# Four chained attentions on one core: image values through the output projection, the last text heads in the next slot, and a rearranged filling

### What is the reference?

```
q = heads(x @ W_q);  k_t, v_t = heads(text @ W_k), heads(text @ W_v)
probs_t = softmax(q k_t * scale);  text_out = probs_t v_t
k_ip, v_ip = heads(ip @ W_k_ip), heads(ip @ W_v_ip)
qsem = l2norm(probs_t @ text)
fused = q k_ip * scale + 0.5 * (qsem . l2norm(ip))
probs_ip = softmax(fused) * spatial_mask
out = (text_out + probs_ip v_ip) @ W_out + b_out + x
```

### What was edited?

- Image values: `image_sum` and the loads of `v_ip` go. `VIP` projects the image rows of two batches repeated per head, VectorE masks them to each head's own channels (`vbT`), `VW` multiplies that with the output weights, `WT` transposes the image weights, and `OUT` of layer 0 adds one product per half.
- `text_product`, `square_norm` and `copy_text` of the last four heads of slot 3 run in the first steps of slot 4 instead of after slot 3; two banks come free six steps later.
- Filling: the constants, `wv0` and the inputs of batches 2 and 3 are loaded after the first stacked queries have landed. The queries of slot 2 move from the filling to step 2 of slot 0, the keys of slot 3 from step 2 to step 12 of slot 0. After each pair of score units ahead of slot 0 TensorE does three 512-column bfloat16 products of zeros.
- `AT` goes from step 16 to 8 or 9, `OUT` from 18 to 16, `Q` from 19 to 18 in text slots.

```diff
-    return (s - 1, H + h - 4) if s >= 1 and s - 1 not in (B - 1, SLOTS - 1) else None
+    return (s - 1, H + h - 4) if 1 <= s < SLOTS else None
...
-    "before": dict(K=[1], Q=[5], NORM=[7], VIP=[7]),
-    "first": dict(K=[2], V=[11], M=[4, 13], Q=[18]),
-    "text": dict(FULL=[0], PT=[4], K=[2], LATE=[3, 5], SEM=[6], SEMT=[8], V=[11], M=[13], AT=[16], OUT=[18],
-                 EARLY=[16, 19], Q=[19]),
...
+    "before": dict(K=[1], Q=[], NORM=[3]),
+    "first": dict(K=[12], VW=[8, 14], VIP=[6, 10], V=[11], M=[4, 13], Q=[2, 18]),
+    "text": dict(FULL=[0], PT=[4], K=[2], LATE=[3, 5], SEM=[6], SEMT=[8], V=[11], M=[13], AT=[8], WT=[14], OUT=[16],
+                 EARLY=[16, 19], Q=[18]),
...
-        keys["Q"] = [("Q", ahead)]
+        keys["Q"] = [("Q", x) for x in {-1: [], 0: [2, 3]}.get(s, [ahead])]
...
+    return [5] if 0 <= s * H + h < B * H + FREED else [5, 6]
...
+    return [2, 3, 4] if s < 0 else [2, 3] if s * H + h < B * H + FREED else [2, 3, 7]
...
+                    if more is not None:
+                        ins = mm(out[0:HALF, half * cols:(half + 1) * cols], more[0][:, half * HALF:(half + 1) * HALF],
+                                 more[1], start=False, stop=True)
...
+                    ins = project(out, wo[:, l], attnT[:], S, [part], (vw[:, b], wT[:]) if l == 0 else None)
...
+                    for half in range(2):
+                        for e in range(2):
+                            keys = ip_keys[:, e, 2 * NIP0 * s:2 * NIP0 * (s + 1)].rearrange("p (b n) -> p b n", b=2)
+                            ins = mm(out[0:HALF, 2 * half * HALF:2 * (half + 1) * HALF],
+                                     wv[0][:, 1, e, half * HALF:(half + 1) * HALF],
+                                     keys.unsqueeze(2).broadcast_to([P, 2, H, NIP0]), start=(e == 0), stop=(e == 1))
+                elif kind == "VW":
...
+                    for i in range(2):
+                        for half in range(2):
+                            ins = mm(out[0:HALF, i * C:(i + 1) * C], vbT[:, half, i, :], wo[:, 0, half, :],
+                                     start=(half == 0), stop=(half == 1))
+                elif kind == "WT":
+                    pe.wait_ge(weights_ready, s + 1)
+                    out = begin(key)
+                    for qt in range(QT):
+                        ins = nc.tensor.transpose(out[0:HALF, qt * P:(qt + 1) * P],
+                                                  fused[:, 0, qt].rearrange("p h n -> p (h n)"), ident[:])
...
+            def zeros_product(dt):
+
+                zeros = probs[:, 0].rearrange("p c q -> p (c q)").bitcast(dt)
+                mm(bank[0][:], zeros[:, 0:P], zeros[:, 0:512], start=True, stop=True)
+
...
+                    if s < 0 and units:
+
+                        for _ in range(3):
+                            zeros_product(BF16)
...
-                if s == B - 1:
-                    for h in quad_heads(QUADS - 1):
-                        text_product(s, h)
...
                     if (s, h) == (-2, 5):
+
+                        act.wait_ge(q_loaded[0], 32)
+                        for name, dst in (("segmask", segmask), ("ident", ident), ("identb", identb),
+                                              ("spatial", spatial), ("bo", bo), ("ipmask", ipmask)):
+                            act.dma_start(dst[:], t[name]).then_inc(loaded_const, 16)
+                        act.dma_start(wv[0][:], t["wv0"]).then_inc(loaded_w[0], 16)
                         for b in range(2, B):
                             load_ctx(act, b)
                             load_x(act, b)
...
-            def image_sum(s, stage):
...
-                link(tt(ipprod[:, 0:2], ipprod[:, 0:2], ipprod[:, 2:4], ALU.add))
-                link(tt(ipprod[:, 0], ipprod[:, 0], ipprod[:, 1], ALU.add))
-                ins = tt(attn[:, qt], ipprod[:, 0], attn[:, qt], ALU.add)
```

More of the change, by code:

```diff
@@ L51 @@
 COPIES = {"K": [slice(0, 3), slice(3, 5), slice(5, 6)], "Q": [slice(1, 6, 2), slice(0, 5, 4), slice(2, 3)]}
-CONSTANTS = 5
+CONSTANTS = 6
 ROWS = NPROD * D
@@ L159 @@
     "filling": dict(K=[1], Q=[3], V=[13], M=[16]),
-    "before": dict(K=[1], Q=[5], NORM=[7], VIP=[7]),
-    "first": dict(K=[2], V=[11], M=[4, 13], Q=[18]),
-    "text": dict(FULL=[0], PT=[4], K=[2], LATE=[3, 5], SEM=[6], SEMT=[8], V=[11], M=[13], AT=[16], OUT=[18],
-                 EARLY=[16, 19], Q=[19]),
-    "after text": dict(FULL=[0], PT=[4], K=[1], LATE=[2, 3], SEM=[6], SEMT=[7], V=[11], M=[14], AT=[16], OUT=[18],
-                       EARLY=[17, 18], Q=[19]),
+    "before": dict(K=[1], Q=[], NORM=[3]),
+    "first": dict(K=[12], VW=[8, 14], VIP=[6, 10], V=[11], M=[4, 13], Q=[2, 18]),
+    "text": dict(FULL=[0], PT=[4], K=[2], LATE=[3, 5], SEM=[6], SEMT=[8], V=[11], M=[13], AT=[8], WT=[14], OUT=[16],
+                 EARLY=[16, 19], Q=[18]),
+    "after text": dict(FULL=[0], PT=[4], K=[1], LATE=[2, 3], SEM=[6], SEMT=[7], V=[11], M=[14], AT=[9], WT=[14], OUT=[16],
+                       EARLY=[17, 18], Q=[18]),
     "steered": dict(FULL=[0], PT=[4], K=[1], LATE=[4, 4], SEM=[5], SEMT=[6], V=[14, 18], M=[13], AT=[7], OUT=[10],
@@ L222, in hops @@
         keys["AT"] = [("AT", last)]
+        if layer(last) == 0:
+            keys["WT"] = [("WT", last)]
         keys["OUT"] = [("OUT", last)]
@@ L225, in hops @@
         keys["NORM"] = [("NORM", 0)]
-        keys["VIP"] = [("VIP", 0)]
+    if s == 0:
+        keys["VW"] = [("VW", 0), ("VW", 1)]
+        keys["VIP"] = [("VIP", 0), ("VIP", 1)]
     if following is not None:
@@ L246 @@
 IMAGE_DVE = [(4, 1), (5, 0), (7, 0), (7, 1), (8, 0), (8, 1), (9, 0), (11, 0), (11, 1), (12, 0), (12, 1)]
-IP_ROOT, IP_EXP, IP_SUMS = 6, 10, 13
+IP_ROOT, IP_EXP = 6, 10
 FIRST, LAST = -3, SLOTS
@@ L256, in hops_at, with hop_banks, score_banks @@
     return hops(s)[step % H] if FIRST <= s <= LAST else []
[L259 to L266, removed]
+FREED = 6
+def hop_banks(s, h):
+    return [5] if 0 <= s * H + h < B * H + FREED else [5, 6]
+def score_banks(s, h):
+    return [2, 3, 4] if s < 0 else [2, 3] if s * H + h < B * H + FREED else [2, 3, 7]
 POOL_HEADS = 2
@@ L287, in __init__ @@
         for s in range(FIRST, LAST + 1):
-            for pos in hops(s):
+            for h, pos in enumerate(hops(s)):
                 for key in pos:
-                    bank = hop_banks(s)[n % len(hop_banks(s))]
+                    bank = hop_banks(s, h)[n % len(hop_banks(s, h))]
                     self.hop[key] = (n, bank, used[bank])
@@ L303, in __init__ @@
                 for unit in score_units(s, h):
-                    banks = score_banks(s)
+                    banks = score_banks(s, h)
                     bank = banks[n % len(banks)]
@@ L396, in program @@
         ipn = sb("ipn", [P, 3, B, NIP0])
-        v_ip = sb("v_ip", [P, 2, NIP0, C])
+        vw = sb("vw", [HALF, B, C])
+        vbT = sb("vbT", [HALF, 2, 2, HALF])
+        ipmask = sb("ipmask", [HALF, 2, HALF])
+        wT = sb("wT", [HALF, S])
         ip_keys = sb("ip_keys", [P, 2, B * NIP0])
@@ L402, in program @@
         fsum = sb("fsum", [P, 2, QT, H])
-        ipprod = sb("ipprod", [P, NIP0, C])
-        ip_values = ipprod[0:B * NIP0, 0, :]
         qfull = sb("qfull", [HALF, 2, S])
@@ L414, in program @@
         semk = sb("semk", [P, 3, KT * S])
-        ip_dram = nc.dram_tensor("ip_dram", [B, NIP0 * C], F32).ap()
         k_dram = nc.dram_tensor("k_dram", [SLOTS, NPROD, HALF * 2 * T], BF16).ap()
@@ L647, in _ @@
                 if s == 0:
+                    queries_to_stack(2)
                     maxima_to_stack(0, 1)
@@ L659, in _ @@
                     maxima_to_stack(s + 1, 0)
[L660 to L670, removed]
                 if s >= 1 and layer(s - 1) == NL - 1:
@@ L675, in _ @@
                     sp.dma_start(t["out"][:, :, b * S:(b + 1) * S], xT[:, :, b * S:(b + 1) * S]).then_inc(out_stored, 16)
-                if -1 <= s and s + 3 < SLOTS:
+                if 0 <= s and s + 3 < SLOTS:
                     queries_to_stack(s + 3)
@@ L797, in text_product, with project @@
                     ins.then_inc(y_full, 1)
-            def project(out, w, src, cols, halves):
+            def project(out, w, src, cols, halves, more=None):
                 for half in halves:
@@ L803, in project @@
                         ins = mm(out[0:HALF, half * cols:(half + 1) * cols], w[:, k, half * HALF:(half + 1) * HALF],
-                                 src[:, k, :], start=(k == 0), stop=(k == 1))
+                                 src[:, k, :], start=(k == 0), stop=(k == 1 and more is None))
+                    if more is not None:
+                        ins = mm(out[0:HALF, half * cols:(half + 1) * cols], more[0][:, half * HALF:(half + 1) * HALF],
+                                 more[1], start=False, stop=True)
                 return ins
@@ L840, in long_hop @@
                         begin(key)
-                    ins = project(out, wo[:, l], attnT[:], S, [part])
+                    if l == 0:
```

(63 more changed lines are left out.)

2 lines of the change are left out of this document (removed).

### What did one profiled run look like?

One profiled execution on the slowest core, in us unless ns is written; L12 is line 12 of the kernel. 1 busy time (PEld: TensorE's weight loads), 2 busy tenths in 40 slices (PEclk: granted clock), 3 DMA queues, 4 the chain that ended last, 5 costly groups with the idle time before them and its releaser, 6 DMA issues.

```text
span 657.5 us, 12240 instructions
## 1 busy us (share of the span) xinstructions
PE 553.0 (84%) x4064; PEld 364.6 (55%) x4064; DVE 389.2 (59%) x1586; ACT 383.5 (58%) x958; POOL 179.4 (27%) x291
## 2 busy tenths in 40 slices
PE   8267999899999999986586878888998899898885
PEld 4144676576667667673344445445655565564552
DVE  1366655453554355428627899987867867767121
ACT  2124565674676567647526777786656756556561
POOL 6101001122104110414535475741411211202021
PEclk9565999999999999996857999899989999999998
DMA  5965723600540140004004142423533514310000
GB/s 148 220 109 152 165 66 62 146 26 25 164 103 18 40 96 1 8 16 109 9 0 112 18 107 40 105 71 78 119 73 68 132 52 93 76 28 1 25 12 10
DMA packets 61569, 47.70 MB, mean 73 GB/s; under 512 B 4329, under 2 KB 59369, under 8 KB 61509
## 3 DMA queue, kind: packets, MB, share of 16 engines
q1 hardware_dynamic: 59077, 44.95, 29.6%
q10 hardware_dynamic: 2432, 1.99, 1.0%
HBM read 29.29 MB, written 17.62 MB: 71 GB/s over the span
## 4 chain that ended last, share of the span: by engine, by line
PE 58%; DVE 19%; ACT 10%; issue 5%; POOL 4%; DMA 3%; SPq 0%; DVEq 0%; POOLq 0%; ACTq 0%
PE bank L795 20%; PE bank L771 8%; PE bank L803 8%; DVE negmax L1222 7%; PE bank L728 5%; PE bank L821 4%; PE bank L851 4%; ACT probs L1003 4%; PE bank L712 3%; DVE bank L1249 2%; DVE rest L1350 2%; DMA qstack<-q_dram 2%; DVE bank L1237 2%; PE bank L893 1%; ACT qsplit L983 1%
## 5 line engine op out<-in xcount | busy, mean ns | idle before, releaser
L1222 DVE TENSOR_REDUCE negmax<-bank 128x2 f32<-128x154 f32 (+5 forms) x640 | 202.1, 368 | 23.8 <-PE bank L712 23.4
L1003 ACT ACTIVATE probs<-bank 128x512 f32<-128x512 f32 x280 | 153.7, 596 | 50.7 <-PE bank L728 31.6
L795 PE MATMUL bank<-early_late,probs 128*128 128x269 f32 x640 | 166.6, 403 | 7.9 <-DVE parts_out L1260 7.5
L795 PEld LDWEIGHTS bank<-early_late,probs 128*128 128x128 f32 x640 | 116.8, 191 | 43.1 <-DVE parts_out L1260 15.0
L1036 ACT ACTIVATE bank<-bank 128x256 f32<-128x256 f32 x160 | 59.3, 371 | 74.0 <-PE bank L795 73.2
L728 PE MATMUL bank<-qstack,kstack 54*128 54x256 bf16 (+1 forms) x640 | 65.2, 282 | 38.8 <-ACT probs L1003 15.1
L712 PE MATMUL bank<-kstack,qstack 48*128 48x256 bf16 x640 | 67.3, 287 | 17.5 <-DMA qstack<-q_dram 11.1
L728 PEld LDWEIGHTS bank<-qstack,kstack 54*128 54x128 bf16 (+1 forms) x640 | 20.1, 94 | 90.4 <-ACT probs L1003 49.5
L1533 POOL TENSOR_TENSOR steered<-steered,semk 128x512 f32<-128x512 f32 x40 | 51.3, 1283 | 61.1 <-ACT steered L983 61.0
L1260 DVE COPY parts_out<-bank 128x13 f32<-128x13 f32 x160 | 24.5, 167 | 65.0 <-ACT bank L1036 64.4
L1511 POOL TENSOR_TENSOR early_late<-vals_wide,colscale 128x26 f32<-128x26 f32 x80 | 17.0, 235 | 156.7 <-PE bank L795 155.8
(11 more groups left out here) (113 smaller groups left out, 695.7 us busy)
## 6 DMA issues: line engine op xcount, KB each, us to landing
kstack<-k_dram SPq DMA_DIRECT2D x32, 240.0 KB
qstack<-q_dram SPq DMA_DIRECT2D x32, 240.0 KB, 4.8
k_dram<-ksplit SPq DMA_DIRECT2D x16, 240.0 KB, 3.6
q_dram<-qsplit SPq DMA_DIRECT2D x16, 240.0 KB, 2.4
k_dram<-ksplit SPq DMA_DIRECT2D x16, 160.0 KB, 2.7
q_dram<-qsplit SPq DMA_DIRECT2D x16, 160.0 KB, 2.0
early_late<-in_text SPq DMA_DIRECT2D x4, 512.0 KB
early_late<-in_text SPq DMA_DIRECT2D x4, 496.0 KB
```

The lines of the kernel that those rows point to most:

```text
L795: ins = mm(out[:, 0:E + COLS], probs[:, n % 8, c, qt * P:(qt + 1) * P], text[:, batch(s) % 2, n % RING, c, 0:E + COLS], start=(c == 0), st ...
L1003: nc.scalar.activation(probs[:, n % 8].rearrange("p c q -> p (c q)"), source, ACT.Exp, scale=SCALE).then_inc(probs_ready, 1)
L1222: return nc.vector.tensor_reduce(dst[:, :, g:z], src[:, :, lo:hi].rearrange("p s (g k) -> p s g k", g=z - g), AX.X, ALU.max, negate=True)
```

### What were the times without the change?

| | |
|---|---|
| time, median of 3 (lowest to highest) | 660.51 us (658.1 to 661.05) |
| profiled execution's own time / its span | 659.42 us / 657.5 us |
| TensorE (PE) busy | 553.0 us, 84% |
| VectorE (DVE) / ScalarE (ACT) / GpSimd (POOL) busy | 389.2 / 383.5 / 179.4 us |
| chain that ended last, by engine | PE 58%, DVE 19%, ACT 10%, issue 5%, POOL 4%, DMA 3% |
| mean granted clock of TensorE | 0.92 |
| median landing of `qstack<-q_dram` | 4.8 us |

### What was expected?

The prediction took a chain through one engine after the other to bound the filling, and TensorE the text stage. It summed 660.5 - 12 + 5 - 13 to about 641 us and predicted 642, 8 times in 10 between 630 and 655.

### Faster or slower?

Slower: a run takes 0.6% more time than it did.

The changed kernel takes 664.82 us against 661.55 us (medians of nine runs each): ratio 1.006, 95% interval 1.0032 to 1.0088. It is slightly slower; 642 us had been forecast. Ratios here are estimated from the fast runs of both kernels, and so are not exactly the quotient of the two medians (1.005). The profiled executions have spans of 662.9 and 657.5 us; slot times come from these and from the profiled execution of each later kernel, one for each.

A forecast was written before the change was run, and what follows sets the result against it.

The forecast's parts named there:

- Filling, 12 us less forecast: Up to about 62 us: earlier queries, projections moved out and products of zeros together save 12 us.
- the 4 us for the first stacked queries: In the filling: holding the bulk loads back gives back about 4 us of the first stacked queries' 8.71 us.
- The fourth keys and the queries of slot 2: In the filling: moving these projections, at half clock on the chain, out of it gives about 6 us.
- Text stage, 5 us more forecast: In the text slots: 13 us of added TensorE work, less 8 us from GpSimd's sums, nets 5 us more.
- the 8 us in return: In the text stage: GpSimd's sums leave the path ahead of the output, some 2.6 us a slot, three times.
- The last heads, 6 us less forecast: End of the text stage: 6.63 us alone on TensorE should nearly vanish in the next slot's gaps.
- The sums in slot 4, 7 us less forecast: Slot after the text: sums from 321.39 to 329.77 us stop holding up output and queries; replacing transpose costs about 1.5 us.
- The strongest way to the other side: Filling and slot after the text give back only 8 us, added products stay: 665 us; chance of slower 0.07.
- its 13 us of products: In the text stage: output, moved queries and keys, image values and transposed weights add 13 us on TensorE.

### Why was the prediction wrong?

The main cause of the slowdown is the late projection of slot 3's keys, moved from step 2 to step 12 of slot 0. With that one number set to 5 the changed kernel goes from 1.006 (1.0032 to 1.0088) to 0.9967 (0.9932 to 1.0001) of the time before. With the queries of slot 2 back in the filling, the keys at step 12 gave 1.011 (1.002 to 1.02) and at step 2 0.9935 (0.991 to 0.9961). At step 12 the keys wait 1.3 us for the bank of PSUM that the values of step 11 hold, and the context rows of slot 1, which SyncE issues after the keys, come right ahead of slot 1's maxima: that store goes from under 1.6 us (keys at step 5) to 10 us, and TensorE waits 1.3 us for what follows it. In the traces with the keys at step 12 and at step 5, slot 1 starts 2.8 us apart (117.2 against 114.4), 1.6 us of it within slot 0; the other 1.2 us lie in the filling, ahead of the moved keys. The rest of the difference in the medians is not placed: slot 4 differs by 3.7 us between these two traces at granted clocks of 0.72 and 0.80, and whether the edit causes that is open.

Behind it stands that the forecast gain of 18.5 us (660.5 to 642; the steps add up to 20) was never there. Step by step:

- Filling, 12 us less forecast, 0.0 measured (the first exponential starts at 52.0 us in both; the first text products, near the 62 us at which the forecast ends the filling, at 62.19 instead of 62.77 us). The prediction counted durations on the old chain as if nothing stood beside it. Of the 4 us for the first stacked queries 1.2 came (landed at 25.07 instead of 26.28 us). The weights of the values, held back with the bulk loads, landed at 34.34 us: TensorE's first product for the values moved from 30.15 to 34.38 us, and the third keys behind it from 40.19 to 44.91 us. The third keys did run at full clock (2.22 instead of 4.07 us), and the split of the queries no longer stood ahead of the first exponential on ScalarE (with queries and keys put back it came at 54.7 us); the two gave back only what the late weights had cost. Loading the weights early again brought no more than 1.0 us, since the store of the first maxima to DRAM, whose round trip the first scores need, then stood 10.07 us behind the context rows on the same queue; with the context rows after it the store took 1.70 us and the filling ended 3.2 us earlier, now right behind a table load on ScalarE; 1.9 us of that were left at the start of slot 1. So other waits stood in parallel with the one that was shortened. Of the Trainium skill, the page "DMA: Bandwidth & Descriptors", section "Queues, rings and completion order", says that on each DMA engine descriptors are consumed in ring order, with one ring there for each issuing queue; the traces agree, 10.07 us behind about 1 MB of context rows against 1.70 us ahead of them.
- The fourth keys and the queries of slot 2 were booked as leaving the filling's chain, for about 6 us. The keys were in slot 0 already (step 2 there), and the queries' projection had run beside the chain (1.95 us from 44.51 us), only their split on it. In slot 0 the queries, 3.86 us at a granted clock of 0.50 where 1.8 us had been forecast, took the place of the keys (4.62 us), and the keys still had to be projected later in the slot. With both put back slot 0 fell from 65.2 to 59.3 us; with the queries put back alone the kernel took 1.011 of the time before.
- Text stage, 5 us more forecast; slots 0 to 2 cost 11.5 us. The products for the output and the image values were priced rightly: 1.1 us a slot (0.22 + 0.43 + 0.45) and in slot 0 some 5 us for the image values (slot 0 grew by 5.3 us with the image values alone). What failed is the 8 us in return. The chain of waits ran through GpSimd's sums for 2.6 us, and that was read as time in which TensorE stood still; it was multiplying text heads meanwhile (busy 2.41 of 2.51 us there), and the lists of its waits in slots 1 to 3 have no row for GpSimd at all.
- The last heads, 6 us less forecast, about 0 measured: moved alone they shift 8 us from slot 3 to slot 4 (122.7 to 122.4 us for both). Slot 4 still held a wait of 6.3 us for GpSimd's sums. With the sums gone too the picture is not better by more than the clock's scatter: slots 3 and 4 take 113.8 us with the image values alone, 116.1 in the whole change, 111.1 to 113.4 in its variants; a gain of some 2 us there is neither shown nor ruled out.
- The sums in slot 4, 7 us less forecast: right, with the image values alone slot 4 took 8.6 us less. It is the one large gain of the change, and the added work of slots 0 to 2 alone used it up: with the image values alone the kernel took 0.9986 (0.9966 to 1.0005) of the time before.

The strongest way to the other side had been put at 665 us, by a filling and a slot 4 that are held elsewhere while the added products stay; that is close to what happened (664.82 us), but it was given as the unlikely case. That the number fits so well is partly luck: it named VectorE's maxima and the stacking, to which the store of the maxima belongs, but neither the late weights of the values nor the context rows ahead of that store, and its 13 us of products leave out the waits of the late keys.

### What carries over to other kernels?

A stretch on the chain of waits is worth its length only if the engine that you mean to relieve stood still in it: look for the wait in that engine's own list first. Before a chain is shortened, ask what runs beside it and ends a microsecond or two earlier; here the weights of the values, the store behind the context rows and ScalarE's table load took the filling's gain in turn. A step that is moved takes along what is issued after it on the same queue, so follow the issuing engine's order to the next small transfer that somebody waits for.

### What did the runs show of the hardware?

- A small store right behind two loads of 512 and 496 KB on one queue took 10.07 us, and 1.70 us ahead of them. The issue of a weight load right behind the two took 4.59 us of SyncE's queue; where it did not stand behind them, 0.32 us.
- Slot 4 of the changed kernel and its variants, with the same instructions, took 49.7 to 54.8 us, at granted clocks from 0.87 to 0.72.
- Between 30 and 40 us the granted clock was 0.50 in the three kernels without the products of zeros. In the seven with them it was 0.50 in the changed kernel and 0.58 to 0.91 in the others. In the changed kernel the third keys then took 2.22 us at a granted clock of 1.00, in the kernel before 4.07 us at 0.58. The products were not run alone.
- The filling's end scatters: the same instructions gave a first exponential at 52.0 us in the kernel before and at 55.4 us in the one with only the last heads moved, at granted clocks of 0.82 and 0.50 between 40 and 50 us.
- In eight of the ten kernels the first exponential started within 0.02 us of the end of a table load on ScalarE (1.28 us each).
